# Attention: the transposed scores follow three rounds behind the scores, not four, with a different order in even and odd rounds

**Trace summary.** The page is one execution under the profiler, slowest core; times in us unless marked ns, Lnnn a source line. Parts: engine busy times, 40 slices in busy tenths (PEclk is TensorE's granted clock), DMA queues, the critical chain, the costliest instruction groups (busy, mean ns, idle before and its releaser), DMA issues. The chain is left out here.

```text
span 1058.5 us, 23412 instructions
## 1 busy us (share of the span) xinstructions
PE 945.7 (89%) x8157; PEld 646.2 (61%) x8157; DVE 795.0 (75%) x1378; ACT 689.4 (65%) x1848; POOL 486.6 (46%) x485
## 2 busy tenths in 40 slices
PE   6779999999999997788988987799999999999986
PEld 3667667676766765334544443576767667676754
DVE  4788878787887875586767764887878878787864
ACT  3457787777878674335555564577778786777854
POOL 3347455484745533032433224464746455473620
PEclk8689999999999998769999998999999999999999
DMA  6101010010001003011203000010100010010011
GB/s 206 46 18 25 20 30 20 20 31 22 21 20 30 20 20 90 11 44 49 81 14 91 3 2 11 11 31 21 30 20 20 21 31 22 21 30 20 20 31 30
DMA packets 30203, 34.46 MB, mean 33 GB/s; under 512 B 5511, under 2 KB 21175, under 8 KB 30135
## 3 DMA queue, kind: packets, MB, share of 16 engines
q1 hardware_dynamic: 28663, 33.04, 12.1%
q10 hardware_dynamic: 1152, 0.52, 0.2%
q0 software_dynamic: 320, 0.01, 0.0%
HBM read 6.10 MB, written 1.05 MB: 7 GB/s over the span
## 5 line engine op out<-in xcount | busy, mean ns | idle before, releaser
L1190 ACT ACTIVATE arena<-PS,arena 128x128 f32<-128x128 f32 x512 | 182.0, 375 | 118.2 <-DVE arena L1557 118.2
L1991 POOL TENSOR_TENSOR arena<-arena,sinT 128x512 f32<-128x512 f32 x128 | 189.4, 1502 | 117.8 <-DVE arena L1512 117.7
L2010 POOL TENSOR_TENSOR arena<-arena 128x1024 f32<-128x1024 f32 x64 | 121.9, 1905 | 91.5 <-DVE arena L1565 91.5
L644 PE MATMUL PS<-arena 128*64 128x128 f32 x1024 | 129.0, 280 | 23.7 <-ACT arena L1171 22.1
L644 PEld LDWEIGHTS PS<-arena 128*64 128x64 f32 x1024 | 113.4, 140 | 54.6 <-ACT arena L1171 47.1
L2004 POOL TENSOR_TENSOR arena<-arena 128x256 f32<-128x256 f32 x64 | 70.2, 1097 | 136.3 <-DVE arena L1526 132.4
L646 PE MATMUL PS<-arena 128*64 128x128 f32 x1024 | 129.0, 280 | 0.0
L646 PEld LDWEIGHTS PS<-arena 128*64 128x64 f32 x1024 | 113.4, 140 | 0.0
L1557 DVE TENSOR_REDUCE arena<-PS 128x4 f32<-128x512 f32 x128 | 87.8, 687 | 31.8 <-PE PS L646 31.0
L1190 ACT ACTIVATION_READ_ACCUMULATOR arena<-PS,arena 128x1 f32 x512 | 109.3, 213 | 0.0
L600 PE MATMUL PS<-wqkv_s,h_in 128*128 128x512 f32 x192 | 93.3, 486 | 13.0 <-DVE h_in L1494 12.0
(11 more groups left out here) (201 smaller groups left out, 2103.0 us busy)
## 6 DMA issues: line engine op xcount, KB each, us to landing
arena<-arena SPq DMA_DIRECT2D x128, 128.0 KB, 2.3
arena<-nsq SPq DMA_DIRECT2D x72, 128.0 KB
arena<-in_L_ffn_wqkv_dram SPq DMA_DIRECT2D x2, 768.0 KB, 6.9
arena<-constants_dram SPq DMA_DIRECT2D x1, 768.0 KB, 7.1
arena<-arena SPq DMA_DIRECT2D x48, 4.0 KB, 1.8
out_dram<-arena SPq DMA_DIRECT2D x3, 256.0 KB, 2.3
w_s<-in_L_ffn_w_dram SPq DMA_DIRECT2D x1, 682.0 KB, 7.9
arena<-in_L_attn_x_dram ACTq DMA_DIRECT2D x8, 64.0 KB, 3.5
```

The lines of the kernel that those rows point to most:

```text
L644: mm(o[0:64].rearrange("p (a c) -> p a c", a=2), qz[:, h, 0:64], split, start=False, stop=h % 4 == 3)
L1190: last = A(p_s[:, k, h, :], sc_ps[:, h * 128:(h + 1) * 128], ACT.Exp, bias=nmax[:, k, h:h + 1], accum_out=den[:, k, h:h + 1])
L1991: last = P.tensor_tensor(rs[:, 512 * c:512 * c + 512].rearrange("p (h a d) -> p h a d", h=HEADS, a=2), swapped, sinT[:, L % 2, j, c, :].re ...
L2010: P.tensor_tensor(p_s[:, k, :, :], p_s[:, k, :, :], rden[:, k, :].rearrange("p (h o) -> p h o", o=1).broadcast_to((128, HEADS, 128)), ALU. ...
```

**Old kernel.**

| What | Value |
|---|---|
| time, median of 3 runs | 1058.94 us (1053.43 to 1060.7) |
| time of the profiled execution | 1060.25 us |
| its span | 1058.5 us |
| TensorE (PE) busy | 945.7 us, 89% |
| VectorE (DVE) busy | 795.0 us, 75% |
| ScalarE (ACT) busy | 689.4 us, 65% |
| GpSimd (POOL) busy | 486.6 us, 46% |
| first exponential of the attention starts | 463.0 us |
| last wide exponential of the attention starts | 644.5 us |

**Reference program.**

```python
x = x + 0.5 * ffn(layernorm(x))
# attention, 16 heads of 8 numbers
qkv = layernorm(x) @ W_attn.T + b_attn
q, k, v = split(qkv)               # to heads: (4, 16, 512, 8)
q = q * f; k = k * f
att = einsum('bhqd,bhkd->bhqk', q, k) / sqrt(8)
att = where(causal, att, finfo.min)
att = softmax(att)
y = einsum('bhqk,bhkd->bhqd', att, v)
x = x + y @ W_proj.T + b_proj
x = x + 0.5 * ffn(layernorm(x))
```

**Change tried.**

`LAG` goes from 4 to 3. The slots "pv" and "o" of a group stay in the same even round as before, because `(r - LAG - 2) // 2` rounds down; the number of rounds stays 36, and the last of them has no transposed scores any more. In even rounds slot 0 comes before unit 1 of the scores; in odd rounds unit 1 of the scores comes before unit 0 of the transposed scores. TensorE and VectorE both follow the new lists; ScalarE and GpSimd have loops of their own, in which only the pair that belongs to a round moves.

```diff
-        PAIRS, LAG = 8 * BATCH, 4
+        PAIRS, LAG = 8 * BATCH, 3
...
-                if r >= LAG + 2:
+                if r >= LAG + 2 and (r - LAG - 2) // 2 < 4 * BATCH - 1:
                     work[1:] = [("pv", (r - LAG - 2) // 2), ("o", (r - LAG - 2) // 2)]
...
-        ROUNDS = PAIRS + LAG
-        ROUND = [("scores", 0), ("transposed", 0), ("scores", 1), ("slot", 0), ("scores", 2),
-                 ("transposed", 1), ("scores", 3), ("slot", 1), ("transposed", 2), ("scores", 4), ("slot", 2)]
+        ROUNDS = PAIRS + LAG + 1
+        ROUNDS_OF = [[("scores", 0), ("transposed", 0), ("slot", 0), ("scores", 1), ("scores", 2),
+                      ("transposed", 1), ("scores", 3), ("slot", 1), ("transposed", 2), ("scores", 4), ("slot", 2)],
+                     [("scores", 0), ("scores", 1), ("transposed", 0), ("slot", 0), ("scores", 2),
+                      ("transposed", 1), ("scores", 3), ("slot", 1), ("transposed", 2), ("scores", 4), ("slot", 2)]]
...
-                for kind, i in ROUND:
+                for kind, i in ROUNDS_OF[r % 2]:
...
-                    if kind == "transposed" and r >= LAG:
+                    if kind == "transposed" and LAG <= r < PAIRS + LAG:
                         st_unit(r - LAG, i)
...
-            for r in range(LAG, ROUNDS - 1):
+            for r in range(LAG, PAIRS + LAG - 1):
```

**Forecast.** The attention stage between the two feed-forward blocks, paced by TensorE working through its rounds in order, was taken to set the end. The terms 29 + 9 - 4 - 6 gave 28 us more: 1086 us, range 1069 to 1102.

**After the run.** The edit cost 6.9% of the run time.

The changed kernel took 1125.39 us (median of 4 runs, 1120.53 to 1134.91) against 1058.88 us for the kernel before: ratio 1.0685, 95% interval 1.0618 to 1.0752, slower by about 66 us by the medians. The parts of the span ahead of it and behind it are as long as before; from its first pair to the start of the second feed-forward block the kernel before needs 208 us and the changed one 276 us.

The account below looks back on a forecast made before the run.

Parts of the forecast that it names:

- a late copy: Even rounds 6 to 34: ScalarE's copy behind two exponentials costs TensorE about 1.9 us in each of 15, 29 us.
- the order: VectorE's maxima chain moves ahead of unit 1's maximum, delaying unit 3 of scores perhaps 0.7 us in 13 rounds, 9 us.
- a shorter drain: End of the attention: one round with transposed scores alone leaves the drain, saving some 4 us.
- covered waits: Attention: the longer rounds cover waits for stack transfers and for the causal mask, saving some 6 us.
- The other way that the forecast weighed: Attention: TensorE's later work hides the late copy, only the shorter drain is left, and the time is about 1054 us.

**Why the prediction was wrong.**

The forecast was 1086 us, slower by 28 us, made up of +29 (a late copy), +9 (the order), -4 (a shorter drain) and -6 (covered waits). The direction came true, and so did the mechanism as far as it went: a copy behind late exponentials makes TensorE wait. The time, 1125.39 us, lies well above the range of 1069 to 1102 us, because the lower clock that came with the idle time was left out of the sum. The idle time itself was met: TensorE was idle 34.2 us longer in the attention, which alone would have given 1093 us, inside the range. Of the two savings one was not there and the other was smaller.

**The main cause.** The changed kernel computes the second form of the scores three rounds behind the first and not four. With that, the exponentials of an odd pair fall into the very round whose value product frees their buffer. ScalarE works in order and has its copy of that product behind two of these exponentials, so TensorE, which needs the copy for its next transpose, waits about 2 us in every even round: 32.0 us in all, against 1.5 us before. The lateness alone, put into the kernel before by one more wait of ScalarE ahead of its exponentials, made that kernel slower by a ratio of 1.0414 (medians 1101.9 and 1055.75 us); with the same wait and the copy moved ahead of the exponentials the ratio was only 1.0053 (medians 1059.6 and 1053.5 us). Moving the copy forward in the changed kernel brought its ratio from 1.0685 to 1.0292 (1125.39 to 1086.37 us): 39 of the 66 us come from the late copy, and with the old order of slots as well 1079.13 us were left.

**The late copy, +29 us: right.** It was worked out as two exponentials of 0.97 us in 15 rounds. The trace shows 30.5 us more of this wait, at 15 places, most of them of 1.95 us. The other way that the forecast weighed, that later work of TensorE hides the late copy, did not come about.

**Left out: the clock, some 34 us.** This is the step that failed. The sum took idle time at its own length and all work at the durations of the kernel before. In the attention the granted clock fell from 0.92 to 0.80, and the same 1302 instructions kept TensorE busy for 214.4 us in place of 180.6 us. The fall comes with the idle: of the 15 waits for the copy, 11 were followed by 4 us at a mean clock of 0.50 to 0.67. The trace of the kernel before held a warning: a wait of 3.10 us for a transfer, from 577.4 to 580.5 us, was followed by two stretches of 4 us at 0.57 and 0.58 (columns as in the window rows above, the clock third from the end):

```profile
576.00:580.00 4.00, 1.37 (x12) 0.74 (x9) 2.04 (x4) 1.92 (x3) 1.50 (x4) 1.00 0.38 113
580.00:584.00 4.00, 3.53 (x14) 1.64 (x15) 1.91 (x5) 1.02 (x1) 0.00 (x0) 0.57 0.00 0
584.00:588.00 4.00, 4.00 (x29) 1.43 (x31) 1.76 (x5) 1.02 (x1) 0.00 (x0) 0.58 0.03 7
```

The Trainium skill says in "TensorE: Matmul & The Clock Gate", section "What's actually happening", that the engine's clock is gated according to how busy it has lately been; by that rule a wait in a chain that TensorE paces can cost more than its own length, and the trace agrees, with stretches at 0.50 behind most of the waits, though 4 of the 15 were followed by 1.00. That the idle brings the lower clock, and not some other part of the change, is shown by the kernel before with the one wait added: 27.7 us of idle came with 17.3 us of longer work, at a clock of 0.85.

**The order of slots, +9 us: about right as a wait, hardly resolved as time.** The change also moves the split of the maxima ahead of a maximum for which the next scores wait. The scores' waits for maxima came to 16.5 us against 10.9 us, and the transpose of the maxima waits 2.9 us that it did not wait before, 8.5 us more in all. In the time with the old order put back the ratio was 1.0632 (1.0585 to 1.068) instead of 1.0685 (1.0618 to 1.0752), which overlap (the medians are 1125.55 and 1125.39 us); with the copy moved forward in both it was 1.019 (1.0141 to 1.0238) instead of 1.0292 (1.0224 to 1.036), which overlap as well.

**The shorter drain, -4 us: wrong.** It was taken for granted that a round less of transposed scores ends the stage sooner. The drain, from the last row maximum to the first input of the second feed-forward block, went from 25.3 to 31.5 us, since the late copy makes TensorE wait there as well, 2.81 and 4.04 us for its two copies against 0.39 us each before. Even with copy and order as before it took 27.1 us (640.1 to 667.2 us), so the lag by itself shortened nothing.

**Covered waits, -6 us: too large.** TensorE waited 3.5 us for stack transfers before and not at all after, but 0.9 us for transfers of the maxima, so 2.6 us were saved. A wait of the value product for the split of the maxima, 1.8 us before, is gone as well. That makes 4.4 us; no wait for GpSimd's causal mask, which the forecast counted too, stands in the attention of either trace. And the lag brings a new wait of that kind that the forecast did not see: the maxima's transfers queue behind 18 stack transfers at three changes of batch. In the changed kernel little of it is seen (0.9 us), presumably because the rounds are longer; as soon as the copy was put right it came out, with 8.7 us, and with the old order as well 14.7 us. That kernel, with the lag alone left of the change, was slower by a ratio of 1.019.

**What stays open.** The parts don't add up by simple sums. The kernel before with the added wait had 55.1 us of idle in the attention at a clock of 0.85; the changed kernel with the old order had 51.4 us at a clock of 0.75, so that 24.0 us more idle than in the kernel before came there with 43.0 us more busy time. Which pattern of waits draws the clock down how far was not separated, nor why the clock stays at 1.00 behind some waits of the same length. Nor was a kernel tried with room for a fourth pair of exponentials, in which the buffer would not have to wait for the value product at all.

**What to carry to other kernels.**

When a pipeline's lag is shortened, look for the buffer that was sized for the old lag: its release can move into the round that needs it, and then the order inside the engine that waits decides what it costs, so what another engine is waiting for goes ahead of what nobody needs yet. Do not count the idle that a change brings to a busy TensorE at its own length where the rows show stretches at half clock after waits: here the attention grew by 2.0 times the added idle in the changed kernel (68 us for 34.2 us), 1.6 times with the wait added alone (45 us for 27.7 us), 1.5 times with the lag alone (19 us for 12.7 us), and 2.8 times with the old order of slots (67 us for 24.0 us). And when a transfer must arrive one round sooner, look at what stands ahead of it in its queue at the places where the rounds are not alike.

**What the runs showed of the hardware that had not been expected.**

How much a short, regular wait costs beyond itself: 15 waits of mostly 2 us, 12 to 23 us apart, took the mean granted clock of the attention from 0.92 to 0.85 when they were added alone, and to 0.80 in the changed kernel, with stretches at 1.00 and stretches at 0.50. Waits of one length differ in what follows: in the changed kernel 11 of the 15 were followed by 4 us at 0.50 to 0.67 and 4 by 4 us at 1.00; with the wait added alone it was 9 (0.50 to 0.72) and 6. And the time of one and the same kernel varies with the clock: 10 runs of the one with the added wait and the copy first spread from 1054.56 us to 1069.35 us; the run of 1069.35 us had a mean clock of 0.947 over the span, that of 1054.56 us 0.964.
